# Two graph-attention layers on one core: first input and last attention turned on TensorE, x and the layer's result in one resident slot, layer-1 work ordered pair by pair

## The chip, the cores and the metric

One Trainium2 chip, one core. The metric is the device time of one launch in microseconds (us). Kernel before: median 956.04 us of 3 runs, 954.75 to 958.4.

## The reference

32 graphs of 256 nodes, 256 features (`x` is 32x256x256, float32) and one adjacency matrix for each graph. Two attention layers run one after the other, each with a residual and a layer norm behind it:

```python
# layer 0: 8 heads of 64
h = (x - mu) * rsqrt(var + 1e-5) * gamma + beta
q, k, v = split(h @ w_qkv.T)
p = softmax(where(adj | eye, q @ k.T * 64**-0.5, -1e6))
x = layernorm(x + (p @ v) @ w_out.T + b_out)
# layer 1: 4 heads of 64, no norm ahead, no added diagonal
q, k, v = x @ Wq, x @ Wk, x @ Wv
p = softmax(where(adj, q @ k.T * 64**-0.5, -max))
out = layernorm(x + (p @ v) @ Wo + bo)
```

## The kernel before

The time axis is a list of 64 graph iterations, j = 0..31 for layer 0 of the 32 graphs and j = 32..63 for layer 1. `over_graphs` writes the first and last iterations out one by one and runs the others in two loops of two iterations each. Every engine has its own function `iteration`, which is the whole order of its instructions; engines meet in semaphores alone. In iteration j TensorE computes the scores of graph j, the projections of graph j+1 and the output product of graph j-2.

**Precision.** Each float32 operand is split into a float16 high and low part, and each product is three matmuls (high by high, high by low, low by high). So ScalarE copies a result from PSUM into a high part (`high_part` L783 to L787, `even_high` L836), and VectorE subtracts it to get the low part (`low_part` L980, L985, `even_low` L1046).

**One pair of heads.** TensorE writes scores (`scores` L1222), VectorE adds the mask and takes the row's bound (`mask_pair` L1068), ScalarE takes the exponential (`exponentials` L861). The even head of the pair is turned by TensorE (`transpose_even` L1237) and split from PSUM. The odd head is split in SBUF (`odd_high` on ScalarE; `odd_low` on VectorE L1054 or on GpSimd L694) and turned by a transposing DMA (`transpose_odd` L524). TensorE then multiplies by the values (`values` L1266 to L1269), VectorE takes the reciprocals of the row sums (`invert_sums` L1080) and scales (`normalise_pair` L1092). Layer 0 has four pairs in an iteration, layer 1 two.

**Attention to result.** ScalarE (L818) and GpSimd (`split_attention` L678) split the attention, a transposing DMA turns it (`transpose_attention` L510), TensorE multiplies with the output weights (`output_product`), VectorE adds the residual (`residual` L997) and takes statistics (L962, L972), GpSimd makes 1/sqrt(var) in four small steps (`normaliser` L637 to L645), ScalarE applies it (`finish_output` L793), SyncE stores (`store` L548).

**Residual.** GpSimd adds the bias to the layer's input (`add_bias` L736) into `x_res`. In layer 0 that input is loaded from HBM a second time (`load_residual`) into `x_res`; layer 1 reads `mid`, a resident array of 32 slots which holds the result of layer 0, copied there by a DMA from `y_out`. In layer 1 the input's split (`split_input`, ScalarE L807, GpSimd L669) and its transposing DMA (`transpose_input` L496) also start from `mid`. `mid` holds the weights as loaded, too, until they are split (`split_weights` L899, L1030).

**First graph.** x is loaded, VectorE takes statistics, GpSimd the normaliser, ScalarE applies it, GpSimd multiplies by gamma (L656) and adds beta (L661), ScalarE and GpSimd split, a DMA turns.

SyncE issues every DMA of the kernel from one queue, in order; an issue behind one that waits comes later too.

The layer-1 part of TensorE's `iteration`, on which most of the prediction rests:

```python
scores(Graph(it, 0), p)
scores(Graph(it, 0), p + 1)
transpose_even(*pairs_back(it, p + 1, 2))
works(it, 2 * p)
values(*pairs_back(it, p, 2))
works(it, 2 * p + 1)
transpose_even(Graph(it, 0), p)
works(it, 2 * p + 2)
values(*pairs_back(it, p + 1, 2))
works(it, 2 * p + 3)
```

`pairs_back(it, p, 2)` is the pair two steps before pair p, so here the same pair of the graph before. `works` 0 and 1 are the two query and key products of graph j+1, 2 its value product, 3 the output product of graph j-2.

## Time and profile before

| | us |
|---|---|
| median of 3 runs | 956.04 |
| profiled execution | 956.81 |
| its span | 953.8 |
| TensorE busy | 896.6 |
| VectorE busy | 868.5 |
| ScalarE busy | 841.6 |
| GpSimd busy | 735.5 |
| first matmul starts | 15.60 |
| first score matmul of layer 1 | 619.02 |
| last output product starts | 944.05 |

The profiled execution's time has 3.0 us around its span. A row of the timeline gives start, duration, engine, line, operation, output<-inputs, sizes, and, in brackets, how long the engine stood idle ahead of it and which instruction let it go. "PE" is TensorE, "DVE" VectorE, "ACT" ScalarE, "POOL" GpSimd, "SPq" SyncE's DMA queue. A matmul's duration is modelled and neighbours overlap; the spacing of starts is what one costs.

### The profile page before, as it was taken

How to read it: one execution, taken by the hardware profiler on the slowest of the kernel's cores; microseconds unless marked ns; L12 is line 12 of the kernel's file. 1: busy time of each engine (PE TensorE's matmuls, PEld its weight loads, DVE VectorE, ACT ScalarE, POOL GpSimd, SP SyncE). 2: the span in 40 equal slices, each digit the busy share in tenths (PEclk: the TensorE clock that was granted, in tenths of full speed). 3: DMA queues.
4: the chain of work that ended last, by engine and by line, in shares of the span. 5: the costliest groups of instructions: out<-in, count | busy, mean ns of one | idle time of the engine just before them, and what ended most of it. 6: DMA issues, size and time to landing. Idle time of an engine off the chain costs nothing. (4 is left out here: it accounts for less than half of the span.)

```text
span 953.8 us, 36881 instructions
## 1 busy us (share of the span) xinstructions
PE 896.6 (94%) x11776; PEld 714.9 (75%) x11776; DVE 868.5 (91%) x2954; ACT 841.6 (88%) x1803; POOL 735.5 (77%) x875
## 2 busy tenths in 40 slices
PE   3899999999999999999999999999999999999984
PEld 2577767777777777777777777788788888888773
DVE  3999989999999999999999998989999999999993
ACT  4799989999998999999899998989899999999883
POOL 6567777777887777787777776687888888888864
PEclk9999999999999999999999999999999999999997
DMA  7469777777777777777777788788776767676873
GB/s 208 86 139 162 158 151 157 157 157 168 159 155 161 156 160 155 167 164 152 165 159 153 158 155 151 137 161 137 128 151 134 151 135 150 139 147 141 150 124 91
DMA packets 458805, 142.82 MB, mean 150 GB/s; under 512 B 425216, under 2 KB 454400, under 8 KB 458752
## 3 DMA queue, kind: packets, MB, share of 16 engines
q1 hardware_dynamic: 458752, 142.14, 73.2%
q8 instruction: 29, 0.48, 0.2%
q14 instruction: 24, 0.20, 0.1%
HBM read 24.64 MB, written 8.39 MB: 35 GB/s over the span
## 5 line engine op out<-in xcount | busy, mean ns | idle before, releaser
L861 ACT ACTIVATE prob<-score_ps,low_max 128x256 f32<-128x256 f32 x768 | 312.7, 477 | 40.8 <-DVE low_max L1068 39.4
L1068 DVE CUSTOM_DVE_ANT_0 score_ps<-score_ps,mask 128x256 f32<-128x256 f32 x768 | 302.3, 456 | 12.1 <-issue 7.8
L1148 PE MATMUL work_ps<-hT,w_hi 128*128 128x256 f16 x1536 | 263.6, 275 | 16.2 <-DMA hT<-h_split 15.6
L1148 PE MATMUL work_ps<-hT,w_lo 128*128 128x256 f16 x768 | 211.0, 275 | 0.0
L678 POOL TENSOR_TENSOR attn_split<-attn,attn_split 128x512 f16<-128x512 f32 x96 | 115.5, 1203 | 73.3 <-ACT attn_split L818 72.0
L1148 PEld LDWEIGHTS work_ps<-hT,w_hi 128*128 128x128 f16 x1536 | 144.8, 99 | 32.5 <-issue 15.8
L694 POOL TENSOR_TENSOR prob_split<-prob,prob_split 128x512 f16<-128x512 f32 x96 | 111.7, 1164 | 53.1 <-ACT prob_split L845 53.0
L1148 PE MATMUL work_ps<-wo_hi,attnT 128*128 128x256 f16 x768 | 138.6, 275 | 7.4 <-DMA attnT<-attn_split 7.4
L980 DVE SCALAR_TENSOR_TENSOR qk_lo<-work_ps,qk_hi 128x512 f16<-128x512 f32 x192 | 130.4, 679 | 5.2 <-ACT qk_hi L783 5.1
L1148 PE MATMUL work_ps<-w_hi,hT 128*128 128x512 f16 (+1 forms) x512 | 133.8, 326 | 0.0
L845 ACT ACTIVATE prob_split<-prob 128x512 f16<-128x512 f32 x192 | 122.3, 637 | 5.0
L705 POOL TENSOR_SCALAR mask<-adj_in 128x512 f32<-128x512 uint8 x64 | 123.3, 1927 | 0.0
L783 ACT ACTIVATE qk_hi<-work_ps 128x512 f16<-128x512 f32 x192 | 113.6, 592 | 10.4 <-PE work_ps L1148 8.9
L1237 PE MATMUL probT_ps<-ident,prob 128*128 128x128 f32 x640 | 104.7, 286 | 16.8 <-DVE probT_lo L1046 10.9
L1046 DVE TENSOR_TENSOR probT_lo<-probT_ps,probT_hi 128x512 f16<-128x512 f32 x160 | 109.2, 683 | 0.0
L1068 DVE DVE_READ_ACCUMULATOR2_ANT low_max<- 128x1 f32 x768 | 108.2, 141 | 0.0
L1222 PE MATMUL score_ps<-qk_hi 64*128 64x256 f16 x768 | 106.5, 274 | 1.5 <-ACT prob L861 1.5
L1237 PEld LDWEIGHTS probT_ps<-ident,prob 128*128 128x128 f32 x640 | 67.4, 141 | 53.0 <-issue 34.3
L836 ACT ACTIVATE probT_hi<-probT_ps 128x512 f16<-128x512 f32 x160 | 95.1, 594 | 12.4 <-PE probT_ps L1237 12.3
L1148 PE MATMUL work_ps<-wo_lo,attnT 128*128 128x256 f16 x384 | 105.6, 275 | 0.0
L1222 PE MATMUL score_ps<-qk_lo,qk_hi 64*128 64x256 f16 x768 | 104.9, 270 | 0.0
L1222 PE MATMUL score_ps<-qk_hi,qk_lo 64*128 64x256 f16 x768 | 104.8, 269 | 0.0
(74 smaller groups left out, 2534.6 us busy)
## 6 DMA issues: line engine op xcount, KB each, us to landing
x_in<-in_x SPq DMA_DIRECT2D x32, 256.0 KB, 2.9
x_res<-in_x SPq DMA_DIRECT2D x32, 256.0 KB, 3.0
mid<-y_out SPq DMA_DIRECT2D x32, 256.0 KB, 2.6
out<-y_out SPq DMA_DIRECT2D x32, 256.0 KB, 2.4
adj_in<-in_adj SPq DMA_DIRECT2D x64, 64.0 KB, 2.3
oddT<-prob_split SPq DMA_TRANSPOSE x192, 3.1
attnT<-attn_split SPq DMA_TRANSPOSE x96, 3.2
mid<-in_wqkv SPq DMA_DIRECT2D x4, 256.0 KB, 6.2
```

The lines of the kernel that those rows point to most:

```text
L678: nc.gpsimd.tensor_tensor(attn_split[b][:, :, 1, :], attn[b][:, :, :], attn_split[b][:, :, 0, :], ALU.subtract).then_inc(attn_lo_done, 1)
L694: nc.gpsimd.tensor_tensor(prob_split[p % 2][:, 1], prob[p % 2][1][:, :, :], prob_split[p % 2][:, 0], ALU.subtract).then_inc(odd_lo_done[p ...
L705: nc.gpsimd.tensor_scalar(mask[g.par][:, :, :], adj_in[g.par][:, :, :], BIG, BIG, ALU.mult, ALU.subtract).then_inc(mask_raw if g.layer is ...
L783: e = nc.scalar.activation(qk_hi[:, qk_place(g, c.index), :], ps[:, :], ACT.Copy, scale=1 / WSCALE)
L845: nc.scalar.activation(prob_split[p % 2][:, 0], prob[p % 2][1][:, :, :], ACT.Copy).then_inc(odd_hi_done, 1)
L861: e = nc.scalar.activation(prob[p % 2][b][:, qt, :], score_ps[p % 2][b][:, qt * NODES:(qt + 1) * NODES], ACT.Exp, bias=low_max[:, p % 2, b ...
L980: e = nc.vector.scalar_tensor_tensor(out=qk_lo[:, qk_place(g, c.index), :], in0=ps[:, :], scalar=1 / WSCALE, in1=qk_hi[:, qk_place(g, c.in ...
L1046: nc.vector.tensor_tensor(probT_lo[p % 2][:, :, :], in_two(probT_ps), probT_hi[p % 2][:, :, :], ALU.subtract).then_inc(probT_lo_done, 1)
L1068: e = nc.vector.tensor_tensor_reduce(sc, sc, mask[g.par][:, qt, :], -SCALE, BIG, ALU.add, ALU.min, low_max[:, p % 2, b, qt:qt + 1])
L1148: m = nc.tensor.matmul(dst, a, b, start=n == 0, stop=n == len(mms) - 1)
L1222: m = nc.tensor.matmul(score_ps[p % 2][b][:, qt * NODES:(qt + 1) * NODES], q[rows, at, qt * P:(qt + 1) * P], k[rows, at, NODES:], start=n ...
L1237: m = nc.tensor.transpose(probT_ps[:, at:at + P], prob[p % 2][0][:, qt, kt * P:(kt + 1) * P], ident[:, :])
```

## The change

1. x is loaded straight into the graph's slot of `mid`; `x_in` is gone. Statistics, normalisation and the residual read it there. `load_residual` is gone, and in layer 0 ScalarE writes the result into the slot itself, so that layer's stores are gone. Waits on `res_loaded` and `stored` become waits on `work_read`, `res_ready` and `finished`. x of graph 1 is loaded second, ahead of gamma, beta and all weights.
2. Graph 0: VectorE applies the norm, gamma and beta (`first_input`), TensorE turns the float32 result into PSUM (`turn_first`, 4 transposes), ScalarE copies the high part and VectorE subtracts the low part straight into `hT`. GpSimd and the transposing DMA have no part in it. TensorE has 30 transposes of the identity ahead of it and 8 behind.
3. The weights' splits are spread: before, all four query/key pieces follow pair 2 and V and OUT pair 3 of iteration -2; now two and two there, V after pair 1 and OUT with the first of layer 1 after pair 3 of iteration -1, and the last three in iterations 0 to 2.
4. Graph 63: TensorE turns its attention into a score bank (`turn_last`), ScalarE and VectorE split from PSUM (`last_low`), the output product waits for that. VectorE, not ScalarE, applies the last norm (`last_output`), with the statistics kept in the idle `x_norm`.
5. In the layer-1 iterations all five engines get another order: TensorE computes the two pairs of scores apart, and what belongs to a pair follows it.
6. `even_split`, `evenT` and their semaphores become lists with one entry.

```diff
-                sp.dma_start(x_in[g.par][:, :, :], nodes_of(x, g)).then_inc(x_loaded[g.par], DMA)
+                sp.dma_start(mid_of(g), nodes_of(x, g)).then_inc(x_loaded[g.par], DMA)
...
-        split_after = {(-2, 2): pieces[:V_PIECE], (-2, 3): pieces[V_PIECE:OUT_PIECE + 1],
-                       **{(0, p): pieces[OUT_PIECE + 1 + p:OUT_PIECE + 2 + p] for p in range(LAYER0.pairs)}}
+        split_after = {(-2, 2): pieces[:2], (-2, 3): pieces[2:V_PIECE], (-1, 1): pieces[V_PIECE:OUT_PIECE],
+                       (-1, 3): pieces[OUT_PIECE:OUT_PIECE + 2],
+                       **{(j, 3): pieces[OUT_PIECE + 2 + j:OUT_PIECE + 3 + j] for j in range(3)}}
...
 # add_bias, GpSimd
-                if g.layer is LAYER0:
-                    pool.wait_ge(res_loaded[g.par], DMA * (g.turn + 1))
-                    source = x_res[g.par][:, :, :]
-                else:
+                if due(g.n - 1):
                     pool.wait_ge(work_read, through(OUT, 0, g.after(-2)))
...
 # finish_output, ScalarE
-                    e = apply_norm(y_norm, y_out[g.par], y[g.par], t)
+                    e = apply_norm(y_norm, mid_of(g) if g.layer is LAYER0 else y_out[g.par], y[g.par], t)
...
 # iteration, SyncE, layer 1
+                    if Graph(it, -1).layer is LAYER1:
+                        transpose_odd(*pairs_back(it, p + 1, 2))
+                    if last.layer is LAYER0:
+                        transpose_attention(last, 0)
                     load_adjacency(Graph(it, 2))
-                    load_residual(Graph(it, -1))
                     if Graph(it, -2).layer is LAYER1:
                         transpose_attention(Graph(it, -2), 0)
+                    transpose_odd(Graph(it, 0), p)
                     transpose_input(Graph(it, 2))
-                    transpose_odd(Graph(it, 0), p)
...
                     store(finished_graph(it))
-                    transpose_odd(Graph(it, 0), p + 1)
...
 # iteration, GpSimd, layer 1
+                    masks(it)
                     if Graph(it, -2).layer is LAYER1:
                         split_attention(Graph(it, -2), 0)
-                    masks(it)
...
 # iteration, ScalarE, layer 1
                     split_attentions(it, 0)
+                    high_parts(it, 2 * p - 1)
                     even_high(*pairs_back(it, p + 1, 2))
-                    high_parts(it, 2 * p - 1)
                     exponentials(Graph(it, 0), p, 0)
+                    split_input(Graph(it, 2))
+                    exponentials(Graph(it, 0), p, 1)
                     high_parts(it, 2 * p)
-                    exponentials(Graph(it, 0), p, 1)
                     odd_high(Graph(it, 0), p)
-                    split_input(Graph(it, 2))
                     high_parts(it, 2 * p + 1)
                     even_high(Graph(it, 0), p)
...
+                    high_parts(it, 2 * p + 2)
                     split_attentions(it, 1)
-                    high_parts(it, 2 * p + 2)
                     odd_high(Graph(it, 0), p + 1)
...
 # iteration, VectorE, layer 1
                     if Graph(it, -1).layer is LAYER1:
-                        normalise_pair(*pairs_back(it, p + 1, 4))
                         low_parts(it, 2 * p - 2)
                         odd_low(*pairs_back(it, p + 1, 2))
                     mask_pair(Graph(it, 0), p)
                     low_parts(it, 2 * p - 1)
+                    even_low(*pairs_back(it, p + 1, 2))
                     invert_sums(*pairs_back(it, p, 2))
-                    low_parts(it, 2 * p)
-                    even_low(*pairs_back(it, p + 1, 2))
                     output_statistics(it, 2 * p - 1)
                     normalise_pair(*pairs_back(it, p, 2))
+                    low_parts(it, 2 * p)
+                    odd_low(Graph(it, 0), p)
                     mask_pair(Graph(it, 0), p + 1)
                     low_parts(it, 2 * p + 1)
-                    odd_low(Graph(it, 0), p)
+                    even_low(Graph(it, 0), p)
                     invert_sums(*pairs_back(it, p + 1, 2))
-                    even_low(Graph(it, 0), p)
+                    normalise_pair(*pairs_back(it, p + 1, 2))
...
 # iteration, TensorE, layer 1
                     scores(Graph(it, 0), p)
+                    transpose_even(*pairs_back(it, p + 1, 2))
+                    values(*pairs_back(it, p, 2))
+                    works(it, 2 * p)
+                    works(it, 2 * p + 1)
                     scores(Graph(it, 0), p + 1)
-                    transpose_even(*pairs_back(it, p + 1, 2))
-                    works(it, 2 * p)
-                    values(*pairs_back(it, p, 2))
-                    works(it, 2 * p + 1)
                     transpose_even(Graph(it, 0), p)
+                    values(*pairs_back(it, p + 1, 2))
                     works(it, 2 * p + 2)
-                    values(*pairs_back(it, p + 1, 2))
                     works(it, 2 * p + 3)
...
+            def first_input():
...
+                for t in range(NT):
+                    e = normalise_rows(normed, mid_of(g), x_norm, t)
+                e.then_inc(x_normed, 1)
...
+                nc.vector.tensor_tensor(scaled[:, :, :], normed[:, :, :], wide(gamma_b), ALU.mult).then_inc(x_scaled, 1)
+                dve.wait_ge(x_scaled, 1)
+                nc.vector.tensor_tensor(h_in[:, :, :], scaled[:, :, :], wide(beta_b), ALU.add).then_inc(h_ready, 1)
+                mean_and_variance(x_norm, 2)
+                dve.wait_ge(h_hi_done, 1)
+                nc.vector.tensor_tensor(hT[0][:, 1], in_two(probT_ps), hT[0][:, 0], ALU.subtract).then_inc(h_lo_done, 1)
...
+            def turn_last(g, p):
+
+                pe.wait_ge(attn_done, g.pair(p) + 1)
+                pe.wait_ge(probs, g.head(p + 1))
+                for t in range(NT):
+                    m = nc.tensor.transpose(last_block(p)[:, t, :], attn[g.half_buffer(0)][:, t, p * P:(p + 1) * P],
+                                            ident[:, :])
+                m.then_inc(last_turned, 1)
```

`normalise_rows` is one `tensor_scalar` of 128x256 with the row's scale and shift.

TensorE's layer-1 loop, second half (odd graph), before; `score_ps00` and `score_ps01` are the two heads of pair 0, `prob10` the even head of pair 1 of the graph before, `prob00` that of pair 0:

```order
L1222 MATMUL score_ps01<-qk_hi,qk_lo 128x256
...
L1222 MATMUL score_ps10<-qk_hi 128x256
...
L1237 MATMUL probT_ps<-ident,prob10 128x128 x4
...
L1148 MATMUL work_ps1<-hT0,w_hi1 128x256 x2
...
L1266 MATMUL value_ps<-v_hi0,probT_hi0 128x65
...
L1148 MATMUL work_ps0<-hT0,w_hi1 128x256 x2
...
L1237 MATMUL probT_ps<-ident,prob00 128x128 x4
```

and now:

```order
L1307 MATMUL score_ps01<-qk_hi,qk_lo 128x256
...
L1322 MATMUL probT_ps<-ident,prob10 128x128 x4
...
L1352 MATMUL value_ps<-v_hi0,probT_hi0 128x65
...
L1227 MATMUL work_ps1<-hT0,w_hi1 128x256 x2
...
L1227 MATMUL work_ps0<-hT0,w_hi1 128x256 x2
...
L1307 MATMUL score_ps10<-qk_hi 128x256
...
L1322 MATMUL probT_ps<-ident,prob00 128x128 x4
```

The scores of pair 1 moved from right behind those of pair 0 to behind both query and key products, so that the transpose of pair 0 now follows a score group.

VectorE in the same half of its loop, before; `prob_split1` is the odd head of pair 1 of the graph before, `probT_lo` even heads, `attn0` what `normalise_pair` writes:

```order
L1054 TENSOR_TENSOR prob_split1<-prob11,prob_split1 128x512
...
L997 SCALAR_TENSOR_TENSOR y0<-work_ps0,x_res0 128x512
L962 BN_STATS y_stats_parts<-y0 128x6 x2
L1080 RECIPROCAL inv_sum<-value_ps 128x4
...
L980 SCALAR_TENSOR_TENSOR qk_lo<-work_ps1,qk_hi 128x512
...
L1046 TENSOR_TENSOR probT_lo1<-probT_ps,probT_hi1 128x512
...
L1068 ISA score_ps10,low_max<-score_ps10,mask1 128x256
...
L980 SCALAR_TENSOR_TENSOR qk_lo<-work_ps0,qk_hi 128x512
L1080 RECIPROCAL inv_sum<-value_ps 128x4
...
L1046 TENSOR_TENSOR probT_lo0<-probT_ps,probT_hi0 128x512
```

and now:

```order
L1129 TENSOR_TENSOR prob_split1<-prob11,prob_split1 128x512
...
L1021 SCALAR_TENSOR_TENSOR y0<-work_ps0,x_res0 128x512
L986 BN_STATS y_stats_parts<-y0 128x6 x2
...
L1121 TENSOR_TENSOR probT_lo1<-probT_ps,probT_hi1 128x512
L1155 RECIPROCAL inv_sum<-value_ps 128x4
...
L1004 SCALAR_TENSOR_TENSOR qk_lo<-work_ps1,qk_hi 128x512
...
L1143 ISA score_ps10,low_max<-score_ps10,mask1 128x256
...
L1004 SCALAR_TENSOR_TENSOR qk_lo<-work_ps0,qk_hi 128x512
...
L1121 TENSOR_TENSOR probT_lo0<-probT_ps,probT_hi0 128x512
L1155 RECIPROCAL inv_sum<-value_ps 128x4
```

Each even head's low part (`probT_lo`) moved ahead of the reciprocal that waits for values.

SyncE's issues in the same half, before:

```order
L476 DMA adj_in1<-in_adj 128x2x256
...
L510 DMA_TRANSPOSE attnT1<-attn_split1 128x8x128
...
L496 DMA_TRANSPOSE hT1<-h_split1 128x8x128
...
L524 DMA_TRANSPOSE oddT0<-prob_split0 128x8x128
...
L548 DMA out<-y_out0 128x2x256
```

and now, with the transpose of the graph before's pair 1 at the head:

```order
L537 DMA_TRANSPOSE oddT1<-prob_split1 128x8x128
...
L497 DMA adj_in1<-in_adj 128x2x256
...
L523 DMA_TRANSPOSE attnT1<-attn_split1 128x8x128
...
L537 DMA_TRANSPOSE oddT0<-prob_split0 128x8x128
...
L509 DMA_TRANSPOSE hT1<-h_split1 128x8x128
```

The transpose of the next graph's input (`hT`) moved behind the one of pair 0's odd head.

## Rows read from the trace of the kernel before

**Rows 1.** Windows (stretch, length, busy PE, PEld, DVE, ACT, POOL; clock; DMA share; GB/s).

```profile
205.00:405.00 200.00, 197.61 (x2580) 152.86 (x2577) 188.17 (x659) 184.98 (x400) 157.03 (x196) 1.00 0.75 159
661.00:861.00 200.00, 194.83 (x2644) 166.07 (x2643) 190.30 (x641) 181.89 (x393) 170.81 (x183) 1.00 0.70 142
```

**Rows 2.** Timeline, SyncE's queue, layer 1: the same issue two iterations apart.

```profile
743.93 0.39 SPq L476 DMA_DIRECT2D adj_in<-in_adj  x1
763.15 0.39 SPq L476 DMA_DIRECT2D adj_in<-in_adj  x1
```

**Rows 3.** Timeline, TensorE, layer 1.

```profile
763.92 0.27 PE L1148 MATMUL work_ps<-hT,w_lo 128*128 128x256 f16 x1
764.38 0.66 PE L1237 MATMUL probT_ps<-ident,prob 128*128 128x128 f32 x4 [0.19 <-DVE probT_lo L1046]
...
766.88 0.19 PE L1269 MATMUL value_ps<-v_hi,oddT 128*128 128x65 f16 x1
767.01 0.28 PE L1148 MATMUL work_ps<-wo_hi,attnT 128*128 128x256 f16 x1
767.13 0.27 PE L1148 MATMUL work_ps<-wo_lo,attnT 128*128 128x256 f16 x1
...
768.22 0.27 PE L1148 MATMUL work_ps<-wo_hi,attnT 128*128 128x256 f16 x1
768.43 0.28 PE L1222 MATMUL score_ps<-qk_hi 64*128 64x256 f16 x2
...
769.64 0.27 PE L1222 MATMUL score_ps<-qk_hi,qk_lo 64*128 64x256 f16 x2
769.84 0.66 PE L1237 MATMUL probT_ps<-ident,prob 128*128 128x128 f32 x4
```

**Rows 4.** Timeline, SyncE's queue, layer 1.

```profile
776.13 1.23 SPq L496 DMA_TRANSPOSE hT<-h_split  x1
777.71 1.23 SPq L524 DMA_TRANSPOSE oddT<-prob_split  x1
```

**Rows 5.** The page's DMA issues: median us from issue to landing last.

```profile
oddT<-prob_split SPq DMA_TRANSPOSE x192, 3.1
```

**Rows 6.** Timeline, VectorE and GpSimd, layer 1.

```profile
768.77 0.68 DVE L1054 TENSOR_TENSOR prob_split<-prob,prob_split 128x512 f16<-128x512 f32 x1
...
913.67 1.27 POOL L736 TENSOR_TENSOR x_res<-mid,bias 128x512 f32<-128x512 f32 x1
913.87 1.61 DVE L1054 TENSOR_TENSOR prob_split<-prob,prob_split 128x512 f16<-128x512 f32 x1
```

**Rows 7.** Timeline, TensorE, first layer-1 iteration: pair 0's last scores, pair 1's first.

```profile
619.58 0.27 PE L1222 MATMUL score_ps<-qk_hi,qk_lo 64*128 64x256 f16 x2
621.34 0.29 PE L1222 MATMUL score_ps<-qk_hi 64*128 64x256 f16 x2 [1.49 <-ACT prob L861]
```

**Rows 8.** Timeline, start of the kernel.

```profile
10.87 3.12 ACT L899 ACTIVATE w_hi<-mid 128x512 f16<-128x512 f32 x5
11.53 0.75 DVE L962 BATCH_NORM_STATS2 x_stats_parts<-x_in 128x6 f32<-128x256 f32 x2 [6.79 <-DMA x_in<-in_x]
12.58 3.60 DVE L1030 SCALAR_TENSOR_TENSOR w_lo<-mid,w_hi 128x512 f16<-128x512 f32 x5
15.60 0.59 PE L1148 MATMUL work_ps<-hT,w_hi 128*128 128x256 f16 x2 [15.60 <-DMA hT<-h_split]
```

**Rows 9.** Timeline, end of the kernel.

```profile
937.85 0.42 DVE L1092 TENSOR_TENSOR attn<-value_ps,inv_sum 128x256 f32<-128x256 f32 x1
938.87 0.61 ACT L818 ACTIVATE attn_split<-attn 128x512 f16<-128x512 f32 x1
944.05 0.27 PE L1148 MATMUL work_ps<-wo_hi,attnT 128*128 128x256 f16 x1 [4.41 <-DMA attnT<-attn_split]
946.58 0.69 DVE L997 SCALAR_TENSOR_TENSOR y<-work_ps,x_res 128x512 f32<-128x512 f32 x1 [5.04 <-PE work_ps L1148]
...
950.07 1.09 ACT L793 ACTIVATE y_out<-y,y_stats_nmr,y_stats_rstd 128x256 f32<-128x256 f32 x2 [5.79 <-POOL y_stats_nmr L645]
```

More of the change, by code:

```diff
@@ L52 @@
 PEEL = 4
+WARM_UP, WARM_AGAIN = 30, 8
 MOVED = ((3,), ())
@@ L124, in moved, with which @@
         return p in MOVED[self.layer.index]
+    def which(self, p):
+        return MOVED[self.layer.index].index(p)
     def turned(self, p):
@@ L879, in norm_input @@
             def norm_input(g):
-                if not g.live or g.layer is LAYER1:
+                if not g.live or g.layer is LAYER1 or g.is_number(0):
                     return
@@ L1177, in output_product @@
                 g = c.graph
-                for half in range(2 - g.layer.index):
+                last = g.is_number(ALL - 1)
+                for half in range(0 if last else 2 - g.layer.index):
                     pe.wait_ge(attnT_loaded[g.half_buffer(half)], DMA * (g.half_turn() + 1))
```

197 lines of the change are left out of this document (131 added, 66 removed).

## The prediction

> **What bounds the kernel now.** I read four views in this order: the windows (which engine is full in which stage), SyncE's queue for the period of a graph, TensorE's timeline for the gaps in it, and the timeline of both ends. In the windows of layer 0 the reader is to see TensorE busy for 197.61 of 200 us and no other engine over 188.17: that layer runs at TensorE's pace. In layer 1 TensorE has 194.83 and VectorE 190.30 [rows 1]. The same SyncE issue recurs after 19.22 us for two graphs, so a layer-1 graph takes 9.61 [rows 2]. In it TensorE's starts are some 0.11 apart for a 256-column matmul. The transpose of pair 0 starts 0.46 behind the product ahead of it, 0.35 more than that, and is let go by VectorE's low part of the transpose before; the output product starts 0.13 behind the values, 0.1 more than their spacing of 0.03. So 9.61 - 0.35 - 0.10 = 9.16 is TensorE's own work. A score group costs 0.21 to enter and 0.20 to leave [rows 3]. Outside these stages stand 15.6 us without a matmul at the start, 1.5 us idle between the two score groups of the first layer-1 graph, and 9.75 us from the last output product to the end of the span at 953.8 [rows 7 to 9]. All sums are against the profiled execution, 956.81, of which 3.0 lie around its span; the median is 0.8 lower. About 0.5%, 4.8 us, is what a measurement of this kernel can tell from no change.
>
> **The change part by part.**
>
> *Residual load and mid store (layer 0).* Two DMAs of 256 KB a graph go, and a few register instructions come for the slot's address. TensorE has 2.4 us of idle in 200 there [rows 1], so at most 32 x 18.5 x 1.2% = 7 could be gained if DMA caused all of it. The idle I found in it is the wait of a transpose on the exponential, not on a DMA. Taken: 0, bounds -3 and +3. What hides the new instructions is VectorE's slack of 11.8 us in 200; if that were gone, 0.1 us a graph would cost 3.
>
> *First graph.* The transposing DMA (3.1 [rows 5]), GpSimd's two 1.3 us steps and the hop to it leave the chain; VectorE's and TensorE's steps are shorter. By these alone the first matmul could come near 11. But the weights become the bound. Five loads of 256 KB follow each other before, x of graph 1 last, landing at 11.4 [rows 8]. Now x of graph 1 is first, so the query/key weights, of which all four must be there, end at about 11.4. One high part is 3.12/5 = 0.62 and one low part 3.60/5 = 0.72 [rows 8], so the first matmul starts at 11.4 + 0.62 + 0.72 + 0.1 = 12.85 instead of 15.60: 2.75 earlier. Some of this is lost, since the splits of the output weights and of the first of layer 1 (1.2 and 0.7 on VectorE) now stand ahead of the first mask. Taken: 2.5; bounds 0.6 (the splits bind) and 4. The 38 transposes of the identity run before h is there or in a gap, and I put no time on them: ScalarE's high parts, not matmul speed, pace that stretch.
>
> VectorE's norm of graph 0 is a float32 operation with one tensor input, which no row shows. Nearest are its 128x256 attention scaling (0.42 [rows 9]) and half of the statistics pair (0.38 [rows 8]), so 0.4 a tile, and 0.8 for two, against 1.09 on ScalarE [rows 9]. The Trainium skill, "VectorE: DVE Perf Modes", section "The perf-mode tier table", lets such an operation run at twice the rate from SBUF. By that page the four of them would save about 0.8 us in all, of which the two at the end lie on the path: the sum would be 0.4 smaller. No row shows that mode.
>
> *First layer-1 graph.* Scores of pair 1 waited 1.49 for an exponential [rows 7]; now a transpose, the values and two query/key products (over 3 us) stand between. Gain 1.2, bounds 0 and 1.5 (the two layer-0 graphs still in flight may take it back).
>
> *Layer 1, steady.* TensorE's work grows: one group of 24 score matmuls becomes two of 12, one more entry and exit: (0.21 - 0.11) + (0.20 - 0.11) = 0.2 [rows 3], so 9.16 + 0.20 = 9.36. Both old gaps should close: the low part of pair 1's transpose now comes before the reciprocal and the query low part on VectorE, and the transpose that it held up stands a score group later, 4.7 us behind the transpose before it in my layout. The values come first after a transpose, and the output product follows the value product, whose operands are long there. What is late next is the input's transposing DMA. It was issued at 776.13, ahead of the odd head's at 777.71, 1.58 apart [rows 4]. Now it is behind it. Laying the iteration out by hand with this stage's durations, the odd head's low part on GpSimd ends 6.4 after the iteration's first score matmul, its DMA is issued at 6.6, the input's at 6.6 + 1.6 = 8.2, landing 3.1 later [rows 5] at 11.3. The query/key product needs it at 9.36 + 1.97 = 11.33. That is a tie; with 0.1 to notice it the wait is 0.06. Predicted period 9.42, gain 0.19, over 28 graphs 5.3 us; bounds 9.36 (7.0) and 9.75 (-3.9). Adjacency, attention and store issues on SyncE keep over 1 us of room, and the odd head of pair 1, now issued at the head of the next iteration, lands about 2 us before its values.
>
> *Last graph.* Between VectorE's attention (ends 938.27) and the output product (944.05) lie ScalarE, GpSimd and a DMA [rows 9]. Now: two transposes at 938.3, ScalarE's copies to 939.5, VectorE's subtraction to 940.15, product at 940.25: 3.8 earlier. From that product's start to the residual 2.5 us pass [rows 9]; twelve matmuls at the 0.11 of rows 3 and 0.4 for the hop to VectorE would be 1.7. Before, TensorE stood idle for 4.4 us ahead of it and ran it slowly; ahead of it stand now 0.8 us or so, and I count the 0.8. The last norm on VectorE saves 0.3 (0.8 against 1.09). Sum 4.9; bounds 3.5 (product still slow) and 5.5.
>
> Sum: 2.5 + 1.2 + 5.3 + 4.9 = 13.9; 956.8 - 13.9 = 942.9, and 0.8 less on the median's scale, 942.1. I give 942.5.
>
> **The rivals.**
>
> *A: the input's DMA is late by more than a tie.* For it: its queue position, and two iterations hang on each other through it, so a wait is not recovered. Against: before, it had 0.7 us to spare (776.13 + 3.1 = 779.2, and the product after it came at 780.0), so half a microsecond of error is hidden by nothing but the layout. If ScalarE's or GpSimd's splits come 0.2 to 0.35 later than laid out, the period is 9.6 to 9.75: the gain of layer 1 is 0 to -3.9, and the time 948 to 952. Chance 0.18.
>
> *B, slower: VectorE and GpSimd collide in every graph.* VectorE's low part of the odd head takes 0.68 when it starts first. When GpSimd's bias addition starts 0.20 earlier (913.67 against 913.87) it takes 1.61, and ends 0.54 after GpSimd's operation does: it was held until the other ended [rows 6]. In this layer that happened in 7 of 30 graphs. In my layout the bias addition ends at 9.2 and this low part starts at 9.44, a margin of 0.25 us. From the point where GpSimd runs 0.25 late, each graph pays up to 0.93. VectorE's own work, back to back, is 9.07 a graph in this stage; 9.07 + 0.93 and its waits is 10.0 to 10.15, and VectorE becomes the bound. Over 28 graphs at 10.14: +14.8 instead of -5.3, so 956.8 - 8.6 + 14.8 = 963. Against it: only the first half microsecond of a graph is exposed, and VectorE being late moves it away from GpSimd again. The Trainium skill, "GPSIMD Engine Reference", section "1. Specifications", says that the two share their SBUF interfaces when VectorE has two SBUF inputs; by that page every graph in which they overlap pays, and the trace agrees (0.68 against 1.61). Chance 0.06.
>
> *C: more than forecast.* The period reaches 9.36, the start gives 4 and the product at the end is fast: 934 to 940. For it: in my layout no transfer but the input's is tight. Against it: 9.36 needs every wait of TensorE at zero. Chance 0.11.
>
> *D: layer 1 gives nothing because pair-by-pair order only moves the wait* (to the values of pair 0, early in the iteration, which need the odd head issued at 6.6: lands 9.7, needed 10.6). That is case A's time, inside it.
>
> **How the numbers follow.** Forecast 0.65 (941 to 947, its own spread from the bounds of start and end), A 0.18, B 0.06, C 0.11. Faster means below 951.3: forecast, C and most of A, 0.85. Within 0.5%: the rest of A, and mixtures of B in part of the graphs, 0.09. Slower, over 960.8: 0.06. The range 937 to 950 leaves out B, the top of A and the bottom of C, and takes in the bounds of start, end and period.
>
> **What would show it.** In the changed profile: a first matmul at about 12.9 without a DMA as its releaser; SyncE's adjacency issues 18.8 apart for two graphs (19.2 is rival A, 20.2 rival B); TensorE's wait on the low part gone and, in its place, one on the input's DMA of under 0.1; VectorE's low part of the odd head at 0.68 throughout; layer 0 at 18.5 as before; the last output product at 940.3 less what was gained before. The prediction is wrong if layer 0's period moves by over 0.1, if the largest wait of layer 1 is one not named here, or if the start gains nothing.

## The result and the profile after

948.72 us, the median of 5 runs (947.78 to 950.24), against 955.04 for the kernel before in as many (954.73 to 958.4): ratio 0.9931, 95% interval 0.9915 to 0.9947. The change is faster by 0.7%, or 6.3 us, about half of what was forecast. The profiled execution took 949.48 (span 947.8) against 956.81 (span 953.8). All runs of the changed kernel had 1.7 us around their span; the profiled one before had 3.0, but others of that kernel had 1.7 to 3.0 too, so this part of the difference is chance of one execution.

Windows of the changed kernel, columns as in [rows 1]:

```profile
10.50:17.30 6.80, 6.07 (x30) 4.61 (x29) 4.11 (x6) 5.32 (x9) 2.94 (x6) 0.50 1.07 322
34.40:37.80 3.40, 3.33 (x34) 2.80 (x35) 1.75 (x4) 2.35 (x6) 3.40 (x3) 0.51 0.42 79
205.00:405.00 200.00, 197.54 (x2591) 152.74 (x2586) 188.16 (x659) 185.02 (x400) 157.56 (x196) 1.00 0.66 131
661.00:861.00 200.00, 199.75 (x2703) 165.21 (x2703) 194.21 (x654) 184.20 (x402) 166.59 (x190) 1.00 0.70 146
932.00:938.90 6.90, 4.71 (x40) 3.67 (x41) 1.36 (x4) 1.74 (x4) 1.36 (x2) 0.51 0.40 92
```

Layer 0's loop is as full as before with a DMA share of 0.66 instead of 0.75, and in layer 1 TensorE has no gap left: 199.75 of 200. SyncE's queue, the same issue two graphs apart [rows 2]:

```profile
768.86 0.39 SPq L497 DMA_DIRECT2D adj_in<-in_adj  x1
787.72 0.39 SPq L497 DMA_DIRECT2D adj_in<-in_adj  x1
```

18.86, so 9.43 a graph, as forecast (9.42). TensorE's timeline in one graph [rows 3]:

```profile
765.53 0.28 PE L1307 MATMUL score_ps<-qk_hi 64*128 64x256 f16 x2
...
766.29 0.66 PE L1322 MATMUL probT_ps<-ident,prob 128*128 128x128 f32 x4
...
767.52 0.38 PE L1227 MATMUL work_ps<-hT,w_hi 128*128 128x256 f16 x2
...
770.02 0.27 PE L1227 MATMUL work_ps<-hT,w_lo 128*128 128x256 f16 x1
770.23 0.28 PE L1307 MATMUL score_ps<-qk_hi 64*128 64x256 f16 x2
```

The product that reads the input's DMA starts 1.99 after the scores (forecast 1.97) and waits for nothing: the tie held. Where the iterations are written out it did not. There SyncE's queue, TensorE, and the DMA view of 896 to 898 (its last number is the us from issue to landing) read:

```profile
896.12 1.24 SPq L509 DMA_TRANSPOSE hT<-h_split  x1
```

```profile
901.18 0.38 PE L1227 MATMUL work_ps<-hT,w_hi 128*128 128x256 f16 x2 [1.37 <-DMA hT<-h_split]
```

```profile
hT<-h_split SPq DMA_TRANSPOSE x1, 4.9
```

That is 4.9 us instead of the 3.1 of [rows 5]. The DMA view of 880 to 947 names two more queues; from 680 to 880 they are silent:

```profile
q8 instruction: 5, 0.08, 0.5%
q14 instruction: 3, 0.02, 0.1%
```

The profile calls them "instruction", and I take them for loads of the engines' own code ("code loads" from here on). They appear around the written-out iterations (22 to 144, 546 to 678, 890 to 930) and nowhere in a loop. Of the changed kernel's transposing DMAs, 68 were under way together with a code load, and 24 of these took over 3.9 us, up to 5.1; none of the other 314 took over 3.5. In all fourteen kept traces no transposing DMA without a code load beside it took over 3.9. The Trainium skill, "Runtime: NRT & Kernel Launch", section "Instruction fetch mechanics", says that the sequencers stream code in 16 KiB blocks and that crossing one is mostly hidden. That is said of the engine that runs the code; the data DMAs beside the loads are slower by these rows.

Start and end of the changed kernel, timeline [rows 8, 9]:

```profile
8.76 0.69 DVE L1075 TENSOR_TENSOR scaled<-normed,gamma_b 128x512 f32<-128x512 f32 x1 [1.62 <-DMA beta_b<-in_beta]
10.24 0.97 PE L1410 MATMUL probT_ps<-ident,h_in 128*128 128x128 f32 x4 [2.37 <-DVE h_in L1077]
12.23 2.19 ACT L923 ACTIVATE w_hi<-mid 128x512 f16<-128x512 f32 x4 [0.39 <-DMA mid<-in_wqkv]
13.64 0.61 PE L1227 MATMUL work_ps<-hT,w_hi 128*128 128x256 f16 x2 [0.73 <-DVE w_lo L1104]
```

```profile
929.12 2.19 SPq L537 DMA_TRANSPOSE oddT<-prob_split  x1
933.45 0.21 PE L1352 MATMUL value_ps<-v_hi,probT_hi 128*128 128x65 f16 x1 [2.09 <-issue]
935.66 0.69 PE L1366 MATMUL score_ps<-ident,attn 128*128 128x128 f32 x2 [0.73 <-DVE attn L1167]
936.14 0.42 PE L1227 MATMUL work_ps<-wo_hi,attnT 128*128 128x256 f16 x1
938.94 0.69 DVE L1021 SCALAR_TENSOR_TENSOR y<-work_ps,x_res 128x512 f32<-128x512 f32 x1 [1.72 <-PE work_ps L1227]
944.37 0.73 DVE L1056 TENSOR_SCALAR y_out<-y,x_stats_rstd,x_stats_nmr 128x256 f32<-128x256 f32 x2 [1.78 <-POOL x_stats_nmr L657]
```

The weights land at 12.2, not 11.4, beta at 8.7, and from 10.5 to 17.3 the granted clock is at its lower level (0.50), through the first products. At the end graph 62's output product (936.14) stands between graph 63's turned attention and its product. It takes 2.6 by starts, at the lower clock (the window from 932.0 to 938.9), and graph 63's product starts at 938.70.

**Where the time went.** The start of the first score matmul of a graph marks each stage. Read from TensorE's timeline, one execution each:

| | graph 0 | 8 | 28 | 32 | 35 | 61 | 63 | span |
|---|---|---|---|---|---|---|---|---|
| before | 24.69 | 175.65 | 545.76 | 619.02 | 651.06 | 903.92 | 923.68 | 953.8 |
| changed | 23.60 | 177.07 | 547.29 | 618.30 | 651.56 | 897.67 | 919.34 | 947.8 |
| e1 layer-1 order old | 24.31 | 178.39 | 548.62 | 619.42 | 651.08 | 903.31 | 924.23 | 950.9 |
| e2 splits old | 25.46 | 174.85 | 545.06 | 615.60 | 649.19 | 897.61 | 917.88 | 945.5 |
| e3 input DMA first | 24.53 | 177.92 | 548.14 | 618.73 | 652.78 | 900.68 | 921.12 | 950.1 |
| e4 two loads back | 24.29 | 177.38 | 547.96 | 621.47 | 656.24 | 902.97 | 923.73 | 953.4 |
| e5 no warming | 24.62 | 174.67 | 544.81 | 616.71 | 650.44 | 897.56 | 916.96 | 943.5 |
| e6 x of graph 1 late | 25.64 | 177.97 | 548.12 | 619.58 | 652.39 | 899.29 | 919.90 | 949.0 |
| e7 more warming | 25.50 | 175.79 | 545.92 | 617.83 | 652.03 | 899.35 | 919.01 | 946.5 |
| e8 bias late | 24.20 | 176.71 | 546.89 | 618.39 | 651.14 | 897.56 | 919.27 | 948.9 |
| e9 splits old, no warming | 25.42 | 173.82 | 543.95 | 615.61 | 649.33 | 895.51 | 914.94 | 940.2 |
| e10 last by DMA | 24.45 | 178.10 | 548.21 | 619.16 | 652.42 | 898.00 | 918.63 | 950.3 |
| e11 as e9, end filled | 24.87 | 173.04 | 543.18 | 615.47 | 649.71 | 896.51 | 915.92 | 945.0 |
| e12 as e9, layer-1 order old | 25.43 | 173.04 | 543.13 | 614.85 | 646.88 | 908.17 | 928.22 | 955.8 |

Changed less before, stage by stage: up to graph 8 +1.4; to 28 +0.1; to 32 -2.3; to 35 +1.2; to 61 -6.8; to 63 +1.9; to the end -1.7; around the span -1.3. The six kernels with the changed start untouched (changed, e1, e3, e4, e8, e10) reach graph 8 at 176.7 to 178.4, 177.6 on average: differences under 1 us in a stage are the spread of one execution.

The first eight graphs can be taken apart further. TensorE's idle time between the two starts is the sum of its rows in the waits view; two such rows of the changed kernel (23.6 to 177.1) and one of e5 (24.6 to 174.7):

```profile
PE value_ps L1352 <- DMA oddT<-prob_split: 4.2, 5, 1.2
PE probT_ps L1322 <- ACT prob L883: 3.1, 4, 1.6
```

```profile
PE value_ps L1352 <- DMA oddT<-prob_split: 1.9, 3, 0.9
```

| | graph 0 to 8 | TensorE idle | of it ahead of values | the rest | stretches at the lower clock |
|---|---|---|---|---|---|
| before | 151.0 | 7.2 | 3.2 | 143.8 | 2 |
| changed | 153.5 | 11.1 | 5.2 | 142.4 | 1 |
| e2 splits old | 149.4 | 8.6 | 3.7 | 140.8 | 0 |
| e5 no warming | 150.1 | 8.9 | 1.9 | 141.2 | 0 |
| e7 more warming | 150.3 | 8.8 | 2.9 | 141.5 | 0 |
| e9 splits old, no warming | 148.4 | 7.1 | 2.8 | 141.3 | 0 |
| e12 as e9, layer-1 order old | 147.6 | 4.2 | 0.3 | 143.4 | 2 |

So a stretch of 3.4 us at the lower clock costs about 1.1 us of TensorE's own work here, and the waits make the larger differences. (The rest is 142.1 to 142.6 in e1, e3, e6, e8 and e10, which have one stretch too, and 143.3 in e4, which has one and two more loads a graph.)

### The profile page after: what moved, and what is told of

It is laid out like the page before. It is cut to its first block and busy times, and to the rows that moved or that the text cites. A ratio compares the mean times of both kernels' runs of the same rounds, so it can differ in the third digit from the quotient of the medians.

```text
span 947.8 us, 36994 instructions
## 1 busy us (share of the span) xinstructions
PE 907.7 (96%) x11822; PEld 717.8 (76%) x11822; DVE 869.2 (92%) x2963; ACT 835.9 (88%) x1800; POOL 720.5 (76%) x871
## 5 line engine op out<-in xcount | busy, mean ns | idle before, releaser
L1227 PEld LDWEIGHTS work_ps<-hT,w_hi 128*128 128x128 f16 x1536 | 143.3, 98 | 23.3 <-DVE y L1021 2.3
```

Source lines behind the costliest of these rows:

```text
L1227: m = nc.tensor.matmul(dst, a, b, start=n == 0, stop=n == len(mms) - 1)
```

## The experiments

The changed kernel's ratio to the kernel before is 0.9915 to 0.9947. The intervals of e1, e4, e5 and e9 lie wholly outside it; those of e2, e3, e6, e7, e8 and e10 overlap it, so their times alone don't show a difference, and what is said of them rests on stages of one trace.

**e1: the layer-1 orders of before.** In all five `iteration` functions the layer-1 branch is that of the kernel before; for TensorE:

```diff
                     scores(Graph(it, 0), p)
-                    transpose_even(*pairs_back(it, p + 1, 2))
-                    values(*pairs_back(it, p, 2))
-                    works(it, 2 * p)
-                    works(it, 2 * p + 1)
                     scores(Graph(it, 0), p + 1)
-                    transpose_even(Graph(it, 0), p)
-                    values(*pairs_back(it, p + 1, 2))
-                    works(it, 2 * p + 2)
+                    transpose_even(*pairs_back(it, p + 1, 2))
+                    works(it, 2 * p)
+                    values(*pairs_back(it, p, 2))
+                    works(it, 2 * p + 1)
+                    transpose_even(Graph(it, 0), p)
+                    works(it, 2 * p + 2)
+                    values(*pairs_back(it, p + 1, 2))
                     works(it, 2 * p + 3)
```

> The changed kernel with the layer-1 orders of the kernel before on all five engines; everything else as changed. Theory 1 (the pair-by-pair order is worth what the forecast said in the loop, and gives part of it back where iterations are written out): a layer-1 graph takes 9.61 again instead of 9.44, the two stalls on the input's DMA near the end of layer 1 (1.4 and 0.7 us) are gone, from the first layer-1 score to that of the last graph 304 us instead of 301, and the time is 2 to 4 above the changed kernel, 951 to 953. Theory 2 (the order gives nothing, the gain is start and end): within 1 of the changed kernel, 948 to 950. Theory 3 (the order is the whole gain): 955 or more.

953.79 (10 runs, 949.29 to 960.08), ratio 0.9988 (0.9967 to 1.0009). A graph takes 9.61 again. In the trace it is 3.1 behind the changed kernel, 5.1 in the medians: the order carries most of the gain, and the written-out stages give part back: from graph 32 to 35 it takes 31.7 (changed kernel 33.3), from 63 to the end 26.7 (28.4). Theory 1 in kind; the runs lie between 1 and 3. Against the kernel before, the rest of the change alone is worth nothing that this run can tell: its interval takes in 1.

**e2: the weights' splits at their old places.**

```diff
-        split_after = {(-2, 2): pieces[:2], (-2, 3): pieces[2:V_PIECE], (-1, 1): pieces[V_PIECE:OUT_PIECE],
-                       (-1, 3): pieces[OUT_PIECE:OUT_PIECE + 2],
-                       **{(j, 3): pieces[OUT_PIECE + 2 + j:OUT_PIECE + 3 + j] for j in range(3)}}
+        split_after = {(-2, 2): pieces[:V_PIECE], (-2, 3): pieces[V_PIECE:OUT_PIECE + 1],
+                       **{(0, p): pieces[OUT_PIECE + 1 + p:OUT_PIECE + 2 + p] for p in range(LAYER0.pairs)}}
```

> The changed kernel with the weights' splits at their old places. Layer 0's first seven iterations take 2.5 us longer in the changed kernel than before. Theory 1 (the output weights' split ahead of the first mask and the splits inside iterations 0 to 2 cost it): the score starts of graphs 1 and 3 come about 2 us earlier, the time is 1.5 to 2.5 lower, 946.5. Theory 2 (the splits lie in slack; the loss is where TensorE's clock is low and which DMA a code load hits): no change beyond 0.5, or slower, because four splits in one place hold up the first query and key product by 1.2.

946.99 (4 runs), ratio 0.9917 (0.9885 to 0.9949). Graph 0 is 1.9 later, graph 8 2.2 earlier: theory 1, in the trace. Spreading the splits wins the first scores and loses more behind them. The median is 1.7 lower, within the noise of four runs. It has no stretch at the lower clock from 18 to 900 us either, though it has the transposes of the identity.

**e3: the input's DMA first.**

```diff
-                    transpose_odd(Graph(it, 0), p)
                     transpose_input(Graph(it, 2))
+                    transpose_odd(Graph(it, 0), p)
```

> The changed kernel with the input's transposing DMA ahead of the one of pair 0's odd head on SyncE in layer 1, nothing else. Theory 1 (written-out iterations are hurt since this DMA has no slack and code loads lengthen it from 3.1 to 4.9 us): the two stalls of 1.37 and 0.68 before the query and key product near the end of layer 1 vanish, and that of 0.9 at its start; the loop stays at 9.44; the time falls by 2 to 3, to 946. Theory 2 (the stalls move to the odd head, whose DMA is now 1.6 later): loop or tail longer, no gain or 1 slower.

951.16 (5 runs), ratio 0.9944 (0.9915 to 0.9973); theory 2. From graph 61 to 63 it takes 20.4 instead of 21.7, but TensorE waited 1.8 between transpose and values at 632. The odd head's DMA, which those values read, was issued at 630.50, 1.4 behind the input's, and took 3.35: this wait is the queue's order, not a code load. The loop alternates 9.45 and 9.56 and gives 1.8 away from graph 35 to 61. In these rows neither of the two DMAs has room to stand second.

**e4: two loads back in layer 0.** Their place in SyncE's layer-0 branch:

```diff
                         transpose_odd(Graph(it, 0), p)
+                        if p == 0:
+                            load_again(Graph(it, -1), 0)
                         if p == 2:
                             transpose_attention(last, 1)
                             transpose_even(Graph(it, 0), p + 1)
+                            load_again(finished_graph(it), 1)
```

> The changed kernel with two loads of 256 KB a layer-0 graph put back at the places of the residual load and of the layer-0 store, into buffers that nobody reads; nothing waits for them but the next load of the same buffer. Theory 1 (the DMAs taken out of layer 0 are worth nothing in its loop but 2 to 3 us in the written-out iterations at its end, where TensorE waited 1.0 and 1.8 for odd heads before): the loop stays at 18.5 a graph, the three graphs from 28 to 31 take 57 instead of 54.8, time 950.5 to 952. Theory 2 (those waits before were chance or came from the waits on the store): no change, 948 to 949.5.

952.7 (10 runs), ratio 0.9965 (0.9951 to 0.9979). In its loop graph 8 to 28 takes 370.6 (370.2), but graph 28 to 32 takes 73.5 as before (73.3) instead of 71.0, and graph 32 to 35, where the last of the loads are still issued, 34.8 instead of 33.3. Waits of 550 to 608, kernel before and e4; the changed kernel has no such row:

```profile
PE value_ps L1266 <- issue: 2.3, 2, 1.5
```

```profile
PE value_ps L1370 <- issue: 1.8, 2, 1.4
```

The rows say "issue" since the profile saw no releaser; the longest of them before, 1.55 at 573.36, ends 0.1 after the landing of an odd head's DMA that was issued at 567.62 and took 5.65, beside a code load. So theory 1 in kind, and more than it said: the DMAs cost nothing in the loop, 2.5 us in its trace from graph 28 to 32, 1.5 from 32 to 35, and 4.0 in the medians, above theory 1's 950.5 to 952. (In the changed kernel the residual load's bytes and the layer-0 store's are gone; e4 puts loads at both places, where one was a store from `y_out` to `mid`, so it is near the old traffic, not equal to it.)

**e5, e7: no transposes of the identity; more of them.** `WARM_UP, WARM_AGAIN` is 30, 8 in the changed kernel, 0, 0 in e5 and 52, 22 in e7.

> The changed kernel without the 38 transposes of the identity at the start. Theory 1 (they are worth nothing: the granted clock was at its upper level from 7 to 10.5 us and fell to the lower one at 10.5, before the first product at 13.6): first score and time unchanged within 0.5. Theory 2 (they bring the moment of full clock forward): the first score comes 0.5 to 1.5 later.

> The changed kernel with 52 transposes of the identity ahead and 22 behind the first input's, so that TensorE has hardly a pause before the first product. Theory 1 (the first products, at half speed until 17.3, run at full speed; but ScalarE's high parts and weight splits pace them): clock full at 13.6, first score 0.5 to 1.5 earlier, time up to 1 lower. Theory 2 (nothing gained, since they overrun the first input's transposes): first product 0.5 later.

e5: 945.73 (4 runs), ratio 0.9882 (0.9851 to 0.9913), 3 us below the changed kernel, which neither theory had. e7: 947.8 (4 runs), ratio 0.9905 (0.988 to 0.9929). Windows of e5:

```profile
14.70:19.60 4.90, 4.90 (x24) 3.47 (x25) 3.77 (x5) 3.28 (x6) 3.01 (x2) 1.00 1.07 306
20.00:60.00 40.00, 32.06 (x381) 23.21 (x380) 33.41 (x107) 32.50 (x70) 24.04 (x25) 1.00 0.45 92
60.00:900.00 840.00, 828.91 (x10993) 656.51 (x10991) 793.65 (x2731) 769.31 (x1666) 666.14 (x790) 1.00 0.69 134
```

Its first products are at the lower level all the same (24 matmuls in 4.9 us, 0.21 apart; the records of the granted clock begin only at 19.6, so the 1.00 of the first row is no reading). What differs comes later: no stretch at the lower level until 930, where the changed kernel has 34.4 to 37.8 and the kernel before had two, 33.0 to 36.4 and 50.0 to 53.4. The graph of that stretch is 1.5 shorter (19.0 from graph 0 to 1, against 20.5). But by the table above the stretch explains only 1.2 of the 3.4 between the two from graph 0 to 8; the other 2.2 are waits, above all 3.3 less ahead of the values, which read the odd heads' DMAs. e7 moves the lower stretch to 20.4 to 23.8, starts graph 0 at 25.5 and reaches graph 8 at 175.8, 1.3 earlier than the changed kernel. The transposes bought a higher clock from 7.0 to 10.4, when TensorE had nothing to do behind 7.9. That they also cause the stretch at 34.4 is not shown: e2 has them and no such stretch, and e12 has none of them and two (33.2 to 36.6 and 50.3 to 53.7). The Trainium skill, "TensorE: Matmul & The Clock Gate", section "Part 4: PE-mode transpose", says that transposes do not count as busy for the clock in the way that matmuls do; here the level rose at 7.0 in a stretch in which TensorE had run only transposes (float32, written as matmuls with the identity), so the trace differs.

**e6: x of graph 1 behind the query and key weights.** In SyncE's start `load_input` of graph 1 moves behind the four loads, in `first_input` its statistics behind the first low part.

> The changed kernel with x of graph 1 loaded behind the query and key weights again, and its statistics behind the first input's split. Theory 1 (loading it second delays beta from 7.0 to 8.8 and the weights from 10.6 to 12.2, and both stand on the path to the first product): first product at 12.0 to 12.5 instead of 13.64, first score 1 us earlier, time 0.5 to 1 lower, or unchanged if the input of graph 1 is what the second iteration waits for. Theory 2 (graph 1's input becomes the bound): second graph's scores later, time 1 higher.

950.72 (5 runs), ratio 0.9938 (0.9915 to 0.9961). Beta landed by 7.4 and the weights' high parts started at 11.02 instead of 12.23, but the first product stayed at 13.66: I had put graph 1's statistics ahead of the low parts on VectorE, and they waited for the x that now came later. The first score came at 25.64, 2.0 later than in the changed kernel. The run shows that the load order delays the weights by 1.2, not what that is worth.

**e8: a later bias addition.** One more GpSimd addition of 128x512 ahead of `add_bias` in each layer-1 iteration (rival B's collision made on purpose).

```diff
+                    nc.gpsimd.tensor_tensor(spare[:, :, :], ident4(), ident4(), ALU.add)
                     add_bias(last)
+
+            def ident4():
+                return wide(gamma_b)
```

> The changed kernel with one more GpSimd addition of 128x512 (gamma to itself, into a buffer that nobody reads) ahead of the bias addition in every layer-1 iteration, which makes that addition start 1.27 later, just ahead of VectorE's low part of pair 1's odd head. Measures rival B of the forecast. If VectorE is held until GpSimd ends: that low part takes 1.3 to 1.6 instead of 0.68 in most graphs, and a layer-1 graph 9.7 to 10.1; time 957 to 967. If the collision is avoided or absorbed (VectorE has 0.4 of slack in a graph): 9.45 to 9.55, time within 3 of the changed kernel.

951.19 (5 runs), ratio 0.9946 (0.9927 to 0.9965). GpSimd and VectorE in one graph of e8, then VectorE's group of that line from 690 to 880 in e8 and in the changed kernel:

```profile
764.54 1.27 POOL L747 TENSOR_TENSOR x_res<-mid,bias 128x512 f32<-128x512 f32 x1
765.29 1.07 DVE L1134 TENSOR_TENSOR prob_split<-prob,prob_split 128x512 f16<-128x512 f32 x1
```

```profile
L1134 DVE TENSOR_TENSOR prob_split<-prob,prob_split 128x512 f16<-128x512 f32 x21 | 19.7, 940 | 0.0
```

```profile
L1129 DVE TENSOR_TENSOR prob_split<-prob,prob_split 128x512 f16<-128x512 f32 x21 | 14.7, 701 | 0.0
```

They collide, more in one graph (1.07) and less in the next (0.80), and VectorE loses 0.24 on average. A graph takes 9.46, so this is absorbed: the second outcome of the expectation. In this order the collision doesn't build up.

**e9: old splits and no transposes of the identity.**

> Old places of the weights' splits and no transposes of the identity, together. Each alone brought graph 8's scores 2.6 to 2.9 us earlier than in the changed kernel and its like (177.5 on average). Theory 1 (two causes that add: VectorE time in iterations -1 to 2, and stretches at the lower clock after the early start): graph 8 at 172 to 173, time 943 to 944.5. Theory 2 (both act by one thing, the lower clock at 34 to 38 us that neither run showed): graph 8 at 174.5, no stretch at the lower clock before 900, time 945.5 to 947.

942.07 (5 runs, 941.97 to 945.18), ratio 0.9879 (0.9859 to 0.9899): the lowest median, 1.2% under the kernel before. Its ratio is not told from e5's (0.9882), so the old splits' part in it is not shown by the times. Graph 8 at 173.8, between the theories: 3.7 earlier than the 177.5 it was set against, less than the 2.7 + 2.8 of the two alone. One reason is in the table above: e2 and e5 each lack the stretch at the lower clock already, and it can be removed but once (1.1). Its windows from 924 to 937:

```profile
924.00:937.00 13.00, 5.50 (x80) 4.49 (x78) 7.39 (x23) 3.95 (x9) 6.23 (x14) 1.00 0.34 83
```

Full clock in the last products, and from graph 63 to the end it takes 25.3 instead of 28.4.

**e10: the last attention through the DMA.** `turn_last` and `last_low` are not called, and the conditions on graph 63 in `transpose_attention`, both `split_attention` and `output_product` are gone.

> The changed kernel with graph 63's attention split by ScalarE and GpSimd and turned by the DMA as for all others; the last norm stays on VectorE. Theory 1 (turning on TensorE takes 3.5 to 4 us out of the chain behind the last attention): from the scores of graph 63 to the end 31.5 to 32.5 instead of 28.5 to 29.6, time 3 to 4 higher, 952 to 953. Theory 2 (its gain is lost, since the last products run at the lower clock in either case and graph 62's product stands in the chain): under 2 higher.

950.04 (8 runs), ratio 0.9947 (0.9932 to 0.9962). In the trace 31.7 from graph 63 to the end, 3.2 over the changed kernel; in the medians only 1.3: theory 1 by the stage, theory 2 by the time. Here the lower clock lasts from 931.4 to the end, through both products. TensorE again waits for the DMA:

```profile
940.49 0.37 PE L1219 MATMUL work_ps<-wo_hi,attnT 128*128 128x256 f16 x1 [3.36 <-DMA attnT<-attn_split]
```

**e11: TensorE kept busy at the end.** e9 plus 14, 8, 14 and 5 transposes of the identity in its waits; two of the places:

```diff
                 if p == 0:
                     pe.wait_ge(probs, g.head(4))
+                fill(score_ps[1][0], 8 - 3 * p)
                 pe.wait_ge(attn_done, g.pair(p) + 1)
```

> The kernel with old splits and without the transposes at the start, plus 14, 8, 14 and 5 transposes of the identity in the four stretches of the last iterations in which TensorE waits (for an exponential, for attention, for the odd head's DMA, for attention). Theory 1 (the lower clock costs the last values, graph 62's and 63's products about 2 us): no stretch at the lower clock between 920 and the last product, end 1 to 2.5 earlier than without them. Theory 2 (other engines pace the end): within 0.5 of the one without, or later by what the transposes overrun.

946.96 (5 runs), ratio 0.9914 (0.99 to 0.9928), 4.9 behind e9: theory 2. In the traces 3.8 of it lie behind graph 63's first score. The first fourteen wait for attention themselves and then stand 1.6 ahead of graph 63's first transpose. The other fourteen ran at the lower clock, past the landing of the odd head's DMA (931.60) that they were to bridge; the values started at 932.76:

```profile
929.77 3.19 PE L1363 MATMUL score_ps<-ident 128*128 128x128 f32 x14
```

**e12: e9 with the layer-1 orders of before** (e1's edit on e9).

> The fastest kernel so far (old splits, no transposes of the identity, 942.07) with the layer-1 orders of the kernel before on all five engines: the worth of the pair-by-pair order with the start out of the way. Theory 1 (0.165 a graph in the loop, 4 us over its 24 graphs, of which the written-out iterations give about half back): time 944 to 946. Theory 2 (nothing is given back, as the forecast had it): 947 to 949.

947.98 (12 runs), ratio 0.9947 (0.9917 to 0.9976), but the runs fall in two groups: seven from 945.73 to 948.15 and five from 954.84 to 957.51. The profiled one is of the upper, 957.51; no trace of the lower group was kept. From graph 35 to 61 it takes 261.3 us, 10.05 a graph, where e1 took 252.2, 9.70 (in the loop alone 10.06 against 9.61). VectorE's group of the odd head's low part from 690 to 860, and one graph of it with GpSimd:

```profile
L1127 DVE TENSOR_TENSOR prob_split<-prob,prob_split 128x512 f16<-128x512 f32 x17 | 25.3, 1486 | 0.0
```

```profile
767.35 1.27 POOL L744 TENSOR_TENSOR x_res<-mid,bias 128x512 f32<-128x512 f32 x1
```

```profile
767.71 1.45 DVE L1127 TENSOR_TENSOR prob_split<-prob,prob_split 128x512 f16<-128x512 f32 x1
```

That is rival B, at its forecast period (10.0 to 10.15), in the other order: with the orders of before, all 17 graphs of that stretch collide, and VectorE's operation ends 0.54 after GpSimd's (769.16 against 768.62), as in [rows 6]. e1 and the kernel before have the same order in these rows and collide only at the ends of the layer (5 and 4 of 28 graphs from 650 to 924), so the order allows the second period and doesn't force it. The lower group's median, 946.6, lies between the theories and 4.5 above e9's 942.07. This is the price of the old order without the collision, if the lower group has none, which is not shown.

## Why the prediction was right, and where it was not

The time lay in the range and the sign was right; the sum, 13.9 against 7.3 in the profiled executions, was not. That the time still lay in the range is in part luck: the DMAs of layer 0, put at nothing, gave 2.3 to 4.0, and without them (e4, 952.7) it would have been over 950. One of the forecast's own signs of being wrong came about: by graph 8 the start gains nothing. The sign on layer 0 did not: its loop takes 370.2 for 20 graphs, before 370.1.

- **Layer 1, steady: right.** 9.36 to 9.42 forecast, 9.39 to 9.45 measured from graph to graph in the loop's main part. The extra score group costs the 0.2 read from [rows 3], both old gaps are gone. The worth of the order is 5.1 by e1's median and 3.1 by its trace (4.5 by e12's lower group against e9, with the doubt above), against 6.5 forecast (5.3 + 1.2). The step that failed: 28 graphs at one period. The loop holds 24 of them. In the others the input's DMA was late three times: 1.37 and 0.68 at 901 and 912, beside code loads (4.9 and 4.8 instead of 3.1), and 0.72 at 633, where it took 3.5 and was issued late. In e9 and e10 graph 61 to 62 takes 9.39, in the changed kernel 10.92, so whether a code load hits it changes with what stands elsewhere in the kernel. I had found that the input's DMA had no slack, and bounded it in the loop alone.
- **First layer-1 graph: wrong sign.** -1.2 forecast, +0.1 in that graph (11.7 against 11.6) and +1.2 from graph 32 to 35. The old wait of 1.49 went. In its place TensorE waited 0.88 ahead of graph 32's values for an odd head's DMA, and in graph 33 0.43 ahead of the values and 0.72 for the input's DMA.
- **The start: wrong.** 2.5 forecast at graph 0; 1.1 there in the profiled execution, 0.2 to 0.5 in its repeats, and 1.1 to 2.7 lost by graph 8. Two terms failed. The transposes of the identity were put at no time; they cost 2.8 by graph 8 and 3.0 in the medians (e5). The spread splits were put at 0.25; by graph 8 they cost 2.7 with the transposes (e2) and 0.9 without them (e9 against e5), both together 3.7 (e9). Why the transposes lengthen the waits ahead of the values stays open. The weights' landing was off by 0.8, 12.2 for 11.4: x of graph 1 ahead of them delays them by 1.2 (e6). The steps behind the landing, 0.62 + 0.72 + 0.1, were right: the first matmul starts at 13.64.
- **Residual load and mid store: mis-sized.** 0 forecast, bounds 3 either way. Gained were 2.3 us by the stages from graph 28 to 32, and 4.0, beyond the bound, by the medians of e4 and the changed kernel, all outside the loop. In the loop the difference is 0.1, as forecast. The step that failed: the waits were looked for in the loop alone.
- **The last graph: mechanism right, size off.** 4.9 forecast, 1.7 measured from graph 63 on; turning on TensorE itself is worth 3.2 by the trace of e10. From graph 63's attention (ends 935.60) to its product 3.1 pass, where 2.0 were forecast. I had not placed graph 62's output product, which stands in the chain and took 2.6 at the lower clock (1.3 in e9), nor the odd head's DMA, 4.3 us from issue to use beside a code load. The norm of two tiles on VectorE took 0.73 for 0.8 forecast. The doubled rate of the Trainium skill, "VectorE: DVE Perf Modes", section "The perf-mode tier table", would have given 0.4 by the forecast's estimate, and the row does not show it.
- **Rivals.** A's cause (the input's DMA) came about in three written-out iterations, not in the loop. B did not happen in the changed order, and e8 shows that its price was too high there: 0.24 of 0.93, and that absorbed. Its mechanism is real in the order before, where e12 found it. (The trace before has it in 6 of 32 graphs, not in 7 of 30.)

Open: what makes e12 fall in one group or the other at a run (in the one trace the period holds for the whole loop), whether e1's highest run (960.08, without a trace) is the same thing, what sets the stretches at the lower clock, and why traces and medians of e1 and e10 differ by 2 us.

## What to carry to other kernels

Price a reordered loop in its written-out ends too: beside code loads a transposing DMA took up to 5.1 us instead of 3.1, so what TensorE waits for needs 2 us of slack there, and bytes that cost nothing in the loop cost 2.3 to 4 us. Work that only keeps TensorE warm cost 3 us at the start and 4.9 at the end here, and was best left out. Ask of every stage both how long TensorE worked and how long it waited: a stretch at the lower clock is easy to see and was the smaller part. Where two engines hold each other up, look for a second period that sustains itself before trusting few runs.

## What the runs showed of the hardware

- A two-input VectorE operation that meets a GpSimd addition in progress is held and ends 0.54 us behind it (1.45 for 0.68, e12 and [rows 6]). With the old order this can repeat in every graph: 10.06 in e12's loop against 9.61 in e1's. One program's runs fell in two groups, 957.2 and 946.6 by their medians; that the lower one is free of it is not shown.
- A transposing DMA took over 3.9 us only when a code load was under way beside it (24 of 68 in the changed kernel, up to 5.1, against none of 314; none in the other traces either). Code loads appeared only around written-out iterations.
- After transposes alone the granted clock rose to its upper level at 7.0 us and fell at 10.4, after 2.4 us of idle TensorE. Later stretches at the lower level, between 33 and 54 us, came once in the changed kernel, twice before and in e12, and not at all in e2, e5 and e9. e9 and e12 differ only in layer 1, so what stands in the first 12 us doesn't settle it. One such stretch cost TensorE about 1.1 us of work time.
